# w1 in four column quarters between the loads of x, 14 identity matmuls, and new orders

**Profile.** The page is one execution under the profiler, slowest core; times in us unless marked ns, Lnnn a source line. Parts: engine busy times, 40 slices in busy tenths (PEclk is TensorE's granted clock), DMA queues, the critical chain, the costliest instruction groups (busy, mean ns, idle before and its releaser), DMA issues.

```text
span 187.0 us, 3886 instructions; the slowest of 8 cores (183.2 to 187.0 us)
## 1 busy us (share of the span) xinstructions
PE 164.6 (88%) x1514; PEld 131.0 (70%) x1514; DVE 125.0 (67%) x238; ACT 98.3 (53%) x176; POOL 54.7 (29%) x105
## 2 busy tenths in 40 slices
PE   0249999999999996986999999999999996698993
PEld 0127888999889994873456777676766766598992
DVE  2368469334986656488989999979887452784340
ACT  3053899103974113261076575849587977541830
POOL 7503569891203451025344010101006120034000
PEclk9999999999999999798589999999999999999999
DMA  5799500291015769297563364600012002000101
GB/s 130 214 268 326 185 0 4 33 65 11 2 44 195 225 119 232 58 271 223 139 146 77 85 166 123 144 1 28 5 43 76 32 0 84 4 0 0 56 4 56
DMA packets 20956, 18.10 MB, mean 97 GB/s; under 512 B 2153, under 2 KB 20170, under 8 KB 20938
## 3 DMA queue, kind: packets, MB, share of 16 engines
q1 hardware_dynamic: 19634, 17.31, 33.2%
q0 software_dynamic: 1088, 0.49, 4.0%
q10 hardware_dynamic: 216, 0.05, 0.1%
HBM read 12.00 MB, written 6.29 MB: 98 GB/s over the span
## 4 chain that ended last, share of the span: by engine, by line
PE 59%; DVE 20%; DMA 6%; ACT 5%; POOL 4%; issue 3%; SPq 1%; DVEq 0%; ACTq 0%; POOLq 0%
PE ring L779 25%; PE ring L904 10%; PE bank L932 6%; PE bank L779 6%; PE pv_ps L951 6%; DMA stage<-in_w1t 4%; DVE den L755 3%; DVE res L720 2%; DVE xn L675 2%; DVE nmax L744 2%; PE ring L908 2%; DMA den<-o_d 2%; DVE res L735 2%; PE bank L935 2%; DVE stats L665 2%
## 5 line engine op out<-in xcount | busy, mean ns | idle before, releaser
L631 ACT ACTIVATE behind_h<-bank 128x1024 f32<-128x1024 f32 (+3 forms) x48 | 36.6, 809 | 10.4 <-PE bank L935 6.0
L779 PE MATMUL ring<-xt,w 128*128 128x512 f32 (+1 forms) x192 | 37.8, 354 | 2.3 <-DVE xt L686 1.4
L746 DVE TENSOR_REDUCE pmax<-ring 128x1 f32<-128x512 f32 (+1 forms) x56 | 34.9, 684 | 3.9 <-PE ring L904 3.2
L779 PEld LDWEIGHTS ring<-xt,w 128*128 128x128 f32 x192 | 30.7, 198 | 7.7 <-DVE xt L686 1.7
L904 PE MATMUL ring<-k_st,q_st 104*128 104x512 bf16 (+1 forms) x96 | 30.6, 371 | 1.9 <-issue 1.1
L691 DVE TENSOR_TENSOR h<-g,h 128x512 fp32r<-128x512 f32 (+1 forms) x32 | 21.5, 700 | 12.1 <-ACT h L576 12.0
L932 PE MATMUL bank<-q_st,k_st 107*128 107x256 bf16 (+3 forms) x192 | 27.0, 249 | 0.0
L586 ACT ACTIVATE g<-ring,b_sb 128x512 f32<-128x512 f32 (+1 forms) x32 | 18.6, 582 | 10.2 <-PE ring L779 8.3
L779 PE MATMUL bank<-w,h 128*128 128x256 f32 x192 | 23.1, 279 | 0.0
L779 PEld LDWEIGHTS bank<-w,h 128*128 128x128 f32 x192 | 23.0, 188 | 0.2
L932 PEld LDWEIGHTS bank<-q_st,k_st 107*128 107x128 bf16 x192 | 17.3, 99 | 6.3 <-ACT behind_h L631 1.6
(11 more groups left out here) (89 smaller groups left out, 223.3 us busy)
## 6 DMA issues: line engine op xcount, KB each, us to landing
k_st<-k_pairs_d SPq DMA_DIRECT2D x8, 384.0 KB, 5.2
k_pairs_d<-k_parts SPq DMA_DIRECT2D x4, 384.0 KB, 3.0
q_st<-q_pairs_d SPq DMA_DIRECT2D x8, 192.0 KB, 3.5
x<-in_x SPq DMA_DIRECT2D x4, 256.0 KB, 5.8
stage<-in_w1t SPq DMA_DIRECT2D x2, 512.0 KB, 7.8
stage<-in_w2t SPq DMA_DIRECT2D x2, 512.0 KB, 10.2
k_pairs_d<-k_parts SPq DMA_DIRECT2D x4, 256.0 KB, 2.5
o_d<-o_sb SPq DMA_DIRECT2D x8, 128.0 KB, 1.8
```

The costliest lines, as they stand in the source:

```text
L631: nc.scalar.activation(probs[u % PROBS_RING][:, :, 0:w], st_ps[u % 2][:, :, 0:w], ACT.Exp, scale=SCALE).then_inc(exp_done, 1)
L746: nc.vector.tensor_reduce(pmax[:, grp, hs, i - 2, piece], src, axis=AX.X, op=ALU.max).then_inc(max_done, 1)
L779: done = nc.tensor.matmul(out, w(pw), acts(pa), start=first and n == 0, stop=last and n == len(PASSES) - 1)
```

**Starting point.**

| | before |
|---|---|
| median time, three runs | 188.47 us |
| profiled execution: time, span of the slowest core | 188.81 us, 187.0 us |
| spans of the 8 cores | 183.2 to 187.0 us |
| PE, DVE, ACT, POOL busy | 88%, 67%, 53%, 29% |
| chain that ended last, by engine | PE 59%, DVE 20%, DMA 6%, ACT 5%, POOL 4% |
| share of that chain of DMA stage<-in_w1t | 4% |
| x loads, w1t loads: issue to landing (median) | 5.8 us, 7.8 us |

**Computes.**

```python
x = L0_attn_x                                  # (4, 1024, 256), float32
x = x + 0.5 * ffn(layernorm(x))                # gelu(x @ proj1.T + b1) @ proj2.T + b2, hidden 1024
x = x + attn(layernorm(x))                     # 16 heads, causal, RoPE on the geo half of q and k
x = x + 0.5 * ffn(layernorm(x))                # the same weights again
```

**Patch.** w1 is loaded in four column quarters (256 of 1,024 hidden columns, both row halves, 256 KB). Quarter e is issued right behind load e of x, and the two small bias loads behind quarter 1. Each quarter is split by one copy on ScalarE and one subtraction on VectorE, and `up 0 m` waits for quarter m // 2 alone. GpSimd does the first two `norm` steps ahead of `constants`. TensorE runs 14 matmuls of `ident` by `ident` into a PSUM bank that is not yet in use, before its first transpose. The order lists of all engines are new, also in the attention part (there the steps stay the same and swap places by a few); the weights after w1 are now numbers 4 to 8.

```diff
+W1 = 4
+WARM = 14
...
     "pe": """
-    transpose 0-1, spread_b2, up 0 0-3, transpose 2, up 0 4, transpose 3, up 0 5-7, down 0 0 0, up 1 0-2,
-    down 0 0 1, down 0 1 0-1, down 0 2 0-1, down 0 3 0-1, up 1 3-5, transpose 4-5, up 1 6-7, qkv 0 0-3,
-    down 1 0 0-1, down 1 1 0-1, down 1 2 0-1, down 1 3 0-1, values 0 0-1, transpose 6-7, maxima 0 0-1, qkv 1 0-1,
-    values 1 0, qkv 1 2, values 1 1, maxima 0 2-5, qkv 1 3, max_rows 0, maxima 1 0-5, maxima 2 0-1, scores 0,
...
+    transpose 0, spread_b2, transpose 1, up 0 0-2, transpose 2, up 0 3-4, transpose 3, up 0 5-7, down 0 0 0,
+    up 1 0-2, down 0 0 1, down 0 1 0-1, down 0 2 0-1, down 0 3 0, transpose 4, down 0 3 1, up 1 3-5, transpose 5,
+    up 1 6-7, qkv 0 0-3, down 1 0 0-1, down 1 1 0-1, down 1 2 0-1, down 1 3 0-1, values 0 0-1, transpose 6-7,
+    maxima 0 0-1, qkv 1 0-1, values 1 0, qkv 1 2, maxima 0 2, values 1 1, maxima 0 3-5, qkv 1 3, max_rows 0,
...
     "dve": """
-    stats 0-1, norm 0, split_w1 0 0, norm 1, transpose 0-1, split_w1 0 1, split_w1 1 0-1, stats 2-3, norm 2-3,
-    up 0 1-4, transpose 2-3, up 0 5-7, down 0 1 1, stats 4, down 0 3 1, stats 5, up 1 1-2, norm 4-5, up 1 3-4,
...
+    stats 0-1, norm 0-1, split_w1 0, transpose 0-1, split_w1 1-2, stats 2-3, norm 2, split_w1 3, up 0 1, norm 3,
+    up 0 2-4, transpose 2-3, up 0 5-7, down 0 1 1, stats 4, norm 4, down 0 3 1, stats 5, up 1 1-2, norm 5, up 1 3-4,
...
     "act": """
-    split_w1 0 0, transpose 0-1, split_w1 0 1, split_w1 1 0-1, up 0 0, spread_b2, weight 2, up 0 1-2, weight 3,
-    transpose 2, up 0 3-4, transpose 3, weight 4, up 0 5-6, weight 5-6, up 0 7, up 1 0-4, transpose 4-5, up 1 5-7,
...
+    split_w1 0-1, transpose 0, spread_b2, transpose 1, split_w1 2-3, up 0 0-1, weight 4, transpose 2, up 0 2-3,
+    weight 5-6, up 0 4-5, transpose 3, up 0 6, weight 7-8, up 0 7, up 1 0-1, transpose 4, up 1 2-4, transpose 5,
...
     "pool": """
-    constants, norm 0-3, weight 2-6, mask_rows, base 0-2, norm 4-5, parts 0 0-3, norm 6, base 3, norm 7,
...
+    norm 0-1, constants, norm 2-3, weight 4-8, mask_rows, base 0-1, norm 4, base 2, norm 5, base 3, parts 0 0-3,
...
-        shapes = [(1, HID), (1, HID), (MT // 2, D), (MT // 2, D), (KT, 4 * P), (KT, D), (KT, D)]
...
-        halves = [slice(0, HID // 2), slice(HID // 2, HID)]
-        weights = [(w1t[P * k:P * (k + 1)], w1[:, :, k:k + 1]) for k in range(KT)]
+        quarters_of_w1 = [slice(HID // W1 * n, HID // W1 * (n + 1)) for n in range(W1)]
+        weights = [(w1t[:, cols], w1[:, :, :, cols]) for cols in quarters_of_w1]
         weights += [(w2t[HID // 2 * n:HID // 2 * (n + 1)], w2[:, :, MT // 2 * n:MT // 2 * (n + 1)]) for n in range(2)]
         weights += [(src, dst[:]) for src, dst in ((wqkt, wqk), (wvt, wv), (wot, wo))]
-        W1 = KT
...
             for e in range(TILES // 2):
                 sp.dma_start(x1[:, 2 * e:2 * e + 2], x_v[:, 2 * e:2 * e + 2]).then_inc(x_loaded[e], 16)
+                load_weight(sp, e)
                 if e == 1:
-                    for n in range(W1):
-                        load_weight(sp, n)
                     for dst, src in biases:
                         sp.dma_start(dst, src).then_inc(bias_loaded, 16)
...
-                pool.wait_ge(w1_lo, KT * len(halves))
+                pool.wait_ge(w1_lo, W1)
...
-            def split_w1(half, k):
-                act.wait_ge(w_loaded[k], 16)
-                nc.scalar.activation(w1[:, 0, k, halves[half]], stage[k][:, 0, halves[half]], ACT.Copy).then_inc(w1_hi, 1)
+            def split_w1(n):
+                act.wait_ge(w_loaded[n], 16)
+                nc.scalar.activation(weights[n][1][:, 0], stage[n][:], ACT.Copy).then_inc(w1_hi, 1)
...
-            def split_w1(half, k):
-                dve.wait_ge(w1_hi, KT * half + k + 1)
-                nc.vector.tensor_tensor(w1[:, 1, k, halves[half]], stage[k][:, 0, halves[half]],
-                                        w1[:, 0, k, halves[half]].bitcast(F32), ALU.subtract).then_inc(w1_lo, 1)
+            def split_w1(n):
+                dve.wait_ge(w1_hi, n + 1)
+                nc.vector.tensor_tensor(weights[n][1][:, 1], stage[n][:], weights[n][1][:, 0].bitcast(F32),
+                                        ALU.subtract).then_inc(w1_lo, 1)
...
             def up(f, m):
-                if f == 0 and m % (MT // 2) == 0:
-                    pe.wait_ge(w1_lo, KT * (m // (MT // 2) + 1))
+                if f == 0 and m % (MT // W1) == 0:
+                    pe.wait_ge(w1_lo, m // (MT // W1) + 1)
...
             pe.wait_ge(consts, 3)
+            for n in range(WARM):
+                nc.tensor.matmul(pv_ps[:, n % 2, 0:P], ident[:], ident[:], start=True, stop=True)
```

More of the change, by code:

```diff
@@ L110 @@
     "pe": """
-    transpose 0-1, spread_b2, up 0 0-3, transpose 2, up 0 4, transpose 3, up 0 5-7, down 0 0 0, up 1 0-2,
-    down 0 0 1, down 0 1 0-1, down 0 2 0-1, down 0 3 0-1, up 1 3-5, transpose 4-5, up 1 6-7, qkv 0 0-3,
-    down 1 0 0-1, down 1 1 0-1, down 1 2 0-1, down 1 3 0-1, values 0 0-1, transpose 6-7, maxima 0 0-1, qkv 1 0-1,
-    values 1 0, qkv 1 2, values 1 1, maxima 0 2-5, qkv 1 3, max_rows 0, maxima 1 0-5, maxima 2 0-1, scores 0,
-    maxima 2 2-5, scores 1, maxima 3 0, sums 0, max_rows 1, maxima 3 1, scores 2, maxima 3 2-3, scores 3,
@@ L116 @@
[L116 to L120, removed]
@@ L121 @@
-    maxima 6 2, sums 16-18, max_rows 5, sums 19, maxima 6 3-4, scores 21, maxima 6 5-6, scores 22, maxima 6 7,
-    scores 23, sums 20-23, maxima 6 8, scores 24, maxima 6 9-10, scores 25, maxima 6 11, scores 26, maxima 6 12-13,
-    scores 27, maxima 7 0-1, scores 28, maxima 7 2, sums 24-25, max_rows 6, sums 26-27, maxima 7 3-4, scores 29,
+    transpose 0, spread_b2, transpose 1, up 0 0-2, transpose 2, up 0 3-4, transpose 3, up 0 5-7, down 0 0 0,
+    up 1 0-2, down 0 0 1, down 0 1 0-1, down 0 2 0-1, down 0 3 0, transpose 4, down 0 3 1, up 1 3-5, transpose 5,
@@ new lines @@
+    up 1 6-7, qkv 0 0-3, down 1 0 0-1, down 1 1 0-1, down 1 2 0-1, down 1 3 0-1, values 0 0-1, transpose 6-7,
+    maxima 0 0-1, qkv 1 0-1, values 1 0, qkv 1 2, maxima 0 2, values 1 1, maxima 0 3-5, qkv 1 3, max_rows 0,
+    maxima 1 0-5, maxima 2 0, scores 0, maxima 2 1-2, scores 1, maxima 2 3-5, scores 2, max_rows 1, maxima 3 0-2,
+    scores 3, maxima 3 3, sums 0, maxima 3 4-5, sums 1-3, max_rows 2, maxima 4 0-1, scores 4, maxima 4 2-3,
+    scores 5, maxima 4 4, scores 6, maxima 4 5-6, scores 7, maxima 4 7, scores 8, maxima 4 8, sums 4, max_rows 3,
@@ new lines @@
+    maxima 4 9, scores 9, maxima 4 10-12, sums 5-7, maxima 4 13, scores 10-11, maxima 5 0-2, scores 12-13,
+    maxima 5 3-4, sums 8, max_rows 4, sums 9-11, maxima 5 5, scores 14-15, maxima 5 6-8, sums 12-15, maxima 5 9,
+    scores 16, maxima 5 10, scores 17, maxima 5 11-13, scores 18, maxima 6 0, scores 19, maxima 6 1, sums 16-19,
+    max_rows 5, maxima 6 2, scores 20, maxima 6 3-4, scores 21, maxima 6 5-6, scores 22, maxima 6 7, sums 20,
+    maxima 6 8, scores 23-24, maxima 6 9-10, scores 25, maxima 6 11-12, scores 26, maxima 6 13, sums 21-23,
@@ L124 @@
+    maxima 7 0, scores 27, maxima 7 1-2, scores 28, sums 24, max_rows 6, sums 25-28, maxima 7 3-4, scores 29,
     maxima 7 5, scores 30, maxima 7 6-7, scores 31, maxima 7 8, scores 32, maxima 7 9, scores 33, maxima 7 10,
-    sums 28-31, maxima 7 11-12, scores 34, maxima 7 13, scores 35, sums 32, scores 36, sums 33, max_rows 7,
-    scores 37-38, sums 34-36, scores 39, sums 37-39, scores 40-41, project 0, scores 42, sums 40, scores 43,
-    project 1, scores 44-45, sums 41-43, scores 46-47, sums 44-47, transpose 8, up 2 0-6, project 2-3, up 2 7,
@@ L128 @@
-    down 2 0 0-1, transpose 9, down 2 1 0-1, up 3 0-7, down 3 0 0-1, down 3 1 0-1
+    sums 29-31, maxima 7 11-12, scores 34, maxima 7 13, scores 35, sums 32, scores 36, sums 33, max_rows 7,
+    sums 34-35, scores 37-38, sums 36, scores 39, sums 37-39, scores 40-41, project 0, scores 42, sums 40-41,
+    scores 43, project 1, scores 44-45, sums 42-43, scores 46-47, sums 44-47, transpose 8, up 2 0-6, project 2-3,
+    up 2 7, down 2 0 0-1, transpose 9, down 2 1 0-1, up 3 0-7, down 3 0 0-1, down 3 1 0-1
@@ L134 @@
     maxima 0 0-1, qkv 1 0-2, maxima 0 2-5, qkv 1 3, maxima 1 0-5, maxima 2 0-5, maxima 3 0-5, maxima 4 0-13,
-    maxima 5 0-13, maxima 6 0-13, maxima 7 0-13, attention 0 0-1, project 0, attention 1 0, project 1, stats 8,
-    norm 8, transpose 8, up 2 1-2, attention 1 1, up 2 3-5, project 2-3, stats 9, up 2 6-7, norm 9, transpose 9,
-    down 2 0 1, down 2 1 1, up 3 1-7, down 3 0 1, down 3 1 1
+    maxima 5 0-13, maxima 6 0-13, maxima 7 0-13, attention 0 0-1, attention 1 0, project 0-1, stats 8, norm 8,
@@ L138 @@
+    transpose 8, up 2 1-2, attention 1 1, up 2 3-5, project 2-3, stats 9, up 2 6-7, norm 9, down 2 0 1, transpose 9,
+    down 2 1 1, up 3 1-7, down 3 0 1, down 3 1 1
     """,
     "act": """
-    split_w1 0 0, transpose 0-1, split_w1 0 1, split_w1 1 0-1, up 0 0, spread_b2, weight 2, up 0 1-2, weight 3,
```

(28 more changed lines are left out.)

**Predicted.** The start chain to the first `up` was taken to bound the kernel: 3.8 us earlier plus 2.6 us of cold start gives 6.4 us, limited by ScalarE to about 5.3, less 0.1: 188.5 - 5.2 = 183.3 us, range 181.3 to 185.8.

**Effect.** The edit cost 1.6% of the run time.

The changed kernel takes 191.03 us (median of four runs, 190.15 to 192.38), against 188.36 us of the kernel before on the same chips: ratio 1.0155, 95% interval 1.0114 to 1.0195. It is 2.7 us slower; 183.3 us was forecast. (The ratios leave disturbed executions out, the medians quoted beside them don't, so a ratio can lie a little off the quotient of two medians.)

What follows compares the result with a forecast made beforehand.

Steps and rivals of the forecast that it cites:

- The later chains keep their length; 0.1 us off for pieces and orders.: Later chains of VectorE and ScalarE: length unchanged; 0.1 us taken off the gain for smaller DMA pieces and other orders.
- The first two loads of x are in by 4.57 us, the quarter of w1 near 5 us; first up at 10.3 us.: Start chain: early landings and one 0.69 us split put the last subtraction before the first up at 10.3 us, 3.8 us earlier.
- The rest of the sum: End of the start chain: second transposes done near 9.0 us, copy 9.6 us, subtraction 10.3 us.
- If TensorE stays warm, the cold start's 2.6 us come back.: First 24 matmuls: 343 ns each against 234 ns later, costing 2.6 us; with identity matmuls warming TensorE, 6.4 us ahead.
- ScalarE passes on only about 5.3 us: ScalarE, fully busy from 22.5 to 32 us, begins GELU near 11.8 instead of 17.20 us, passing on about 5.3 us.
- That an earlier start reaches the end: TensorE runs almost without a gap from 14 to 50 us, so the end moves with its first up and early pace.
- The named way to a slower time: Late 1 KB pieces and bias transfers hold TensorE to 14.5 us, attention orders cost 1 us: 189.8 us; slower given 0.04.

**Why the prediction was wrong.**

The forecast was 183.3 us (range 181.3 to 185.8), 5.2 us faster; measured were 191.03 us, 2.7 us slower. **The main cause is the new work orders.** With every list from the first down part on put back, and all the rest of the change kept, the kernel took 188.02 us, the time of before (ratio 1.0018, interval 0.9992 to 1.0044, against 1.0155 for the whole change). The gain that was to outweigh them did not come, because the first down part starts no earlier: at 28.38 us in the median of the cores, against 28.25 us before.

- **"The later chains keep their length; 0.1 us off for pieces and orders."** This step failed, and it set the sign. (a) TensorE's transpose of the fifth pair of tiles was moved in between two halves of the down product, ahead of up blocks that used to cover it. From the residual to the transposes it takes 4.5 us for that pair and 5.2 us for the next; TensorE had about 4.2 us of other work for each, so it waited 0.33 and 0.99 us, and at each wait it lost another 0.16 us of overlap between neighbouring matmuls. The stretch grew from 17.84 to 19.53 us on each core. With those two transposes alone put back it was 17.84 us again and the ratio fell from 1.0155 to 1.0082. (b) In the attention part, the stretch from the first to the last scores is 61.2 us in the median of the cores, and 59.8 us with all the later lists put back. With those transposes, the stores and loads of keys and queries and the splits of the query parts put back, it was still 61.17 us (189.28 us in all), so what is left is the order of maxima, scores, sums and row maxima on TensorE and ScalarE. ScalarE is busy for less of the start under it: in the six microseconds that begin 6 us behind the first scores it is busy 2.6 instead of 3.7 us in the median of the cores. That this is how the order costs its time is inferred, and which swap does it was not tried.
- **"The first two loads of x are in by 4.57 us, the quarter of w1 near 5 us; first up at 10.3 us."** This failed. The 4.57 us was read from a kernel in which nothing stood between the two loads of x. Now 256 KB of w1 stand there, and the second pair of x tiles came at 6.5 to 8.8 us. Both norms follow it, also that of the first pair, since VectorE's list has the second pair's statistics ahead of it: the second norm ended at 11.79 us on core 0, not near 7.8 us. The first up started at 13.54 us (median of the cores, 11.9 to 15.2 us) instead of 14.23 us. With both loads of x ahead of w1 it started at 11.28 us. The rest of the sum was near: from the end of the second transposes to the first up it gave 1.3 us, and 1.5 us was measured on every core. The Trainium skill says, in DMA: Bandwidth & Descriptors, section Queues, rings and completion order, that each DMA engine takes the descriptors of a ring in order; the traces agree, as on each core the second load of x landed behind the quarter issued ahead of it (quarter at 4.5 to 7.1 us, x at 6.5 to 8.7 us).
- **"If TensorE stays warm, the cold start's 2.6 us come back."** The premise was the mistake. The identity matmuls ended at 7.70 us on core 0, the transposes waited for x until 10.25 us, and the clock, up at about 7 us, was down again from 10.6 to 20.9 us, over the very matmuls it was meant for. From the first up to the first down product it took 14.72 us with the 14 matmuls and 14.71 us without, and the whole kernel's times with and without them are not separated (ratios 1.0155 and 1.0112, intervals 1.0114 to 1.0195 and 1.0066 to 1.0157). The Trainium skill, in TensorE: Matmul & The Clock Gate, section What's actually happening, calls the low clock the default which activity releases; the traces agree (first record of the full clock at 4.6 to 7.3 us with the 14 matmuls, at 17.4 to 19.8 us without), and on core 0 the clock fell again at 10.6 us, behind the gap from 7.70 to 10.25 us.
- **"ScalarE passes on only about 5.3 us"** (5.4 by its own figures, 17.20 less 11.8). Not reached, since TensorE was never that far ahead. The mechanism is real: in a kernel with both first loads of x ahead of w1 and the later lists as before, the one core that started `up` at 10.12 us with the clock up then waited 1.5 us in two places for ScalarE's GELU. It reached the first down product at 24.6 us and ended at 181.3 us, against 27.9 and 185.1 us for the same core before: even a start like the one forecast passed on 3 to 4 us there, and 4.7 us on the best core (179.6 against 184.3 us), not 5.3 us.
- **That an earlier start reaches the end** was right. With both first loads of x ahead of w1 and the later lists as before, the median core ended at 181.9 instead of 184.8 us and the kernel took 186.54 us (ratio 0.9893, interval 0.9841 to 0.9946; one of its four executions took 189.15 us).
- **The named way to a slower time**, a first up held to 14.5 us and 1 us lost by the orders, came near in its sizes: the first up started at 14.75 us on the slowest core, and the orders cost 1.4% (ratio 1.0155 against 1.0018), some 2.6 us. Its mechanism was another one, late pieces of w1 and bias loads; in the changed kernel TensorE waited on no core for the bias, and the load that came late was that of x. With x ahead of w1 and the new orders it did occur: there two cores waited 2.1 and 2.6 us for the bias load and were held to 12.9 and 13.7 us. It was given a chance of 0.04, although the landing times of x and of the quarter, on which the gain rested, were read from the old issue order.

**What to carry to other kernels.**

When loads are interleaved so that one comes earlier, list which load now comes later and what hangs on it; a landing time read from the old order holds for the old order only. Before a step with a long chain over other engines is moved ahead in a list, compare that chain (here 4.5 and 5.2 us) with the work that stands over it (4.2 us). A warm-up that ends before the real work brought nothing that could be told here, since the clock fell in between; with x ahead of w1 it fell on three cores even without a gap between the warm-up and the transposes. A longer warm-up was not tried. Look at every core: their loads land microseconds apart, and the core that waits longest and falls back to the low clock sets the time.

**What the runs showed of the hardware that was not expected.**

- The clock rises and falls at different times on cores that run the same program: in the kernel with x first, three of eight cores kept the full clock behind the 14 identity matmuls, and five fell to half for some stretch, two of them for about 7 us (from about 11 to 18 us), and these had waited 2.1 and 2.6 us for a load. The spans lay 6.8 us apart (181.9 to 188.7 us), against 3.8 us in the kernel before (183.2 to 187.0 us).
- Identical fronts start at different times: the median core's first up lay between 12.46 and 14.04 us in four kernels whose loads and first steps are the same, so a single profile can't tell a change of 1 us there. The second load of x landed between 6.5 and 8.9 us on the cores of these four.
